# Rounding the feed-forward weights on VectorE and ScalarE instead of GpSimd

### What does this kernel compute?

```python
def _quant_dequant_fp8(x):
    M, K = x.shape
    C = K // CHUNK
    xr = x.reshape(M, C, CHUNK)
    amax = jnp.max(jnp.abs(xr), axis=-1, keepdims=True)
    scale = jnp.maximum(amax, 0.0001) / FP8_MAX
    q = (xr / scale).astype(jnp.float8_e4m3fn)
    deq = q.astype(jnp.float32) * scale
    return deq.reshape(M, K)
...
x = x + jnp.tanh(g_xattn[0]) * _L0_xattn_ref(_layernorm(x, axis=-1), ctx_4096, ctx_4096)
x = x + jnp.tanh(g_ffn[0]) * _L0_ffn_ref(_layernorm(x, axis=-1), L0_ffn_A_w, L0_ffn_B_w, L0_ffn_Wq_w, L0_ffn_keys)
x = x + jnp.tanh(g_xattn[1]) * _L1_xattn_ref(_layernorm(x, axis=-1), ctx_4096, L1_xattn_Wq, L1_xattn_Wk, L1_xattn_Wv, L1_xattn_Wo)
x = x + jnp.tanh(g_ffn[1]) * _L1_ffn_ref(_layernorm(x, axis=-1), L1_ffn_W0, L1_ffn_bias0, L1_ffn_W1, L1_ffn_bias1)
```

### What was edited?

Adding and subtracting the power moves from GpSimd to VectorE, scaling back moves to ScalarE as eight activations of 128x128 a unit. The power is worked out in bf16 from the upper half of each float, in one buffer where there were three. The output buffers no longer share memory with the powers, and are two. On VectorE the two new calls follow `powers` directly; on ScalarE the new call stands ahead of the copies of the same unit. GpSimd keeps its other calls. The other calls keep their order on every engine; the rest of the diff wraps loads and waits into functions.

```diff
-        u_power = take("u_power", [P, RING, 2 * KD, P])
-
-        u_out = carve(place["u_power"], WORK)("u_out", [P, RING, 2, KD * P])
+        u_power = take("u_power", [P, 2 * KD, P], BF16)
+        u_out = take("u_out", [P, 2, 2, KD * P])
...
-                if u >= RING:
-                    dve.wait_ge(prep_stored[r], 16 * (u // RING))
-                dve.tensor_scalar(u_power[:, r, :, :].bitcast(I32), u_scaled[:, r, :, :].bitcast(I32), 0x7F800000,
+                if u:
+                    dve.wait_ge(prep_round, 2 * u)
+                upper = u_scaled[:, r, :, :].bitcast(U16).rearrange("p k (c h) -> p k c h", h=2)[:, :, :, 1]
+                dve.tensor_scalar(u_power[:, :, :].bitcast(U16), upper, 0x7F80,
                                   None, ALU.bitwise_and).then_inc(prep_power, 1)
                 dve.wait_ge(prep_power, 2 * u + 1)
-                dve.tensor_scalar(u_power[:, r, :, :], u_power[:, r, :, :], LOWEST_EXPONENT, ROUNDER,
+                dve.tensor_scalar(u_power[:, :, :], u_power[:, :, :], LOWEST_EXPONENT, ROUNDER,
                                   ALU.max, ALU.mult).then_inc(prep_power, 1)
 
-            def added(pool, u):
+            def added(dve, u):
                 r = u % RING
-                pool.wait_ge(prep_power, 2 * u + 2)
-                pool.tensor_tensor(u_scaled[:, r, :, :], u_scaled[:, r, :, :], u_power[:, r, :, :], ALU.add)\
-                    .then_inc(prep_deq, 1)
...
+                dve.wait_ge(prep_power, 2 * u + 2)
+                dve.tensor_tensor(u_scaled[:, r, :, :], u_scaled[:, r, :, :], u_power[:, :, :], ALU.add)\
+                   .then_inc(prep_round, 1)
...
+            def rounded(dve, u):
                 r = u % RING
...
+                dve.wait_ge(prep_round, 2 * u + 1)
+                dve.tensor_tensor(u_scaled[:, r, :, :], u_scaled[:, r, :, :], u_power[:, :, :], ALU.subtract)\
+                   .then_inc(prep_round, 1)
...
-            def dequantised(pool, u):
+            def dequantised(act, u):
                 r = u % RING
-                pool.wait_ge(prep_deq, 3 * u + 2)
-                pool.tensor_tensor(u_scaled[:, r, :, :], u_scaled[:, r, :, :], spread(u_scale[:, r, :]), ALU.mult)\
-                    .then_inc(prep_deq, 1)
+                act.wait_ge(prep_round, 2 * u + 2)
+                for c in range(2 * KD):
+                    last = act.activation(u_scaled[:, r, c, :], u_scaled[:, r, c, :], ACT.Copy, scale=u_scale[:, r, c:c + 1])
+                last.then_inc(prep_deq, 1)
...
             def turned(act, u, half):
-                r = u % RING
                 act.wait_ge(prep_T, 2 * u + half + 1)
-                act.copy(u_out[:, r, half, :], bank[7][:, :]).then_inc(prep_T_sb, 1)
+                if u >= 2:
+                    act.wait_ge(prep_stored[u % 2], 16 * (u // 2))
+                act.copy(u_out[:, u % 2, half, :], bank[7][:, :]).then_inc(prep_T_sb, 1)
...
@@ the list of GpSimd
             inverse_deviation(pool, "attn", 1)
-            prep.added(pool, 6)
-            prep.rounded(pool, 6)
-            prep.dequantised(pool, 6)
...
@@ the list of ScalarE
             attn_act.keys_rows(act, 1)
+            prep.dequantised(act, 7)
             prep.turned(act, 7, 0)
...
@@ the list of VectorE
             prep.powers(dve, 8)
+            prep.added(dve, 8)
+            prep.rounded(dve, 8)
             attn_dve.weights(dve, 0, 0)
```

More of the change, by code:

```diff
@@ L13 @@
 I32 = mybir.dt.int32
+U16 = mybir.dt.uint16
 F32R = mybir.dt.float32r
@@ L192, in build @@
         raw_loaded = [sem(f"raw_loaded{r}") for r in range(RING)]
-        ctxT_loaded = sem("ctxT_loaded")
+        ctxT_loaded = [sem(f"ctxT_loaded{t}") for t in range(T)]
         stored = sem("stored")
@@ L215, in normalise @@
             dve.wait_ge(invstd[phase], t * 2 + 2)
+            if phase == "mix" and t:
+                dve.wait_ge(mix_spectra, t * 3)
             dve.tensor_scalar(dst, xs[:, t, :], mv[:, t, 0:1], rstd[:, t, 1:2], ALU.subtract, ALU.mult)\
@@ L230, in build @@
         prep_power = sem("prep_power")
+        prep_round = sem("prep_round")
         prep_deq = sem("prep_deq")
@@ L233, in build @@
         prep_T_sb = sem("prep_T_sb")
-        prep_stored = [sem(f"prep_stored{r}") for r in range(RING)]
+        prep_stored = [sem(f"prep_stored{r}") for r in range(2)]
         def spread(a):
@@ L248, in scales @@
                 if u >= RING:
-                    dve.wait_ge(prep_deq, 3 * (u - RING) + 3)
+                    dve.wait_ge(prep_deq, u - RING + 1)
                 dve.tensor_reduce(u_abs[:, r, :], u_raw[:, r, :, :], AX.X, ALU.max, apply_absolute_value=True)\
@@ L299, in turn @@
                 if half == 0:
-                    pe.wait_ge(prep_deq, 3 * u + 3)
+                    pe.wait_ge(prep_deq, u + 1)
                 if 2 * u + half > 0:
@@ L339, in spectra_k @@
                     pe.wait_ge(mix_prod, t * 2)
+                else:
+                    pe.wait_ge(first_tables_loaded, 16)
                 pe.matmul(bank[1][:, :], mat["to64"], ctx_sb[:, t, :], start=True, stop=True).then_inc(mix_spectra, 1)
@@ L351, in correlate @@
                     pe.wait_ge(mix_corr_sb, t)
+                else:
+                    pe.wait_ge(tables_loaded, 32)
                 for c in range(KD):
@@ L408, in w_hat, with tanh_gates @@
                 act.copy(w_hat[:, b, :], bank[5][:, :]).then_inc(mix_w, 1)
+            def tanh_gates(act):
+                act.wait_ge(gates_loaded, 32)
+                act.activation(gates[:, 0:4], gates[:, 0:4], ACT.Tanh).then_inc(gate_ready, 1)
             def corr(act, t):
@@ L464, in update @@
                 dve.wait_ge(mix_back, t * 2 + 2)
+                if t == 0:
+                    dve.wait_ge(gate_ready, 1)
                 dve.scalar_tensor_tensor(out=xs[:, t, :], in0=bank[5][:, :], scalar=gates[:, 0:1],
@@ L494, in route @@
                 pe.wait_ge(moe_nT_sb, t + 1)
+                if t == 0:
+                    pe.wait_ge(low_loaded, 64)
                 for c in range(KD):
@@ L589, in weigh, with gain @@
                    .then_inc(moe_gate, 1)
+            def gain(dve):
+                dve.wait_ge(gate_ready, 1)
+                dve.tensor_scalar(small[:, 0:1], gates[:, 2:3], 2.0, None, ALU.mult).then_inc(consts_ready, 1)
             def update(dve, t):
                 dve.wait_ge(moe_out, t + 1)
+                if t == 0:
+                    dve.wait_ge(consts_ready, 1)
                 dve.scalar_tensor_tensor(out=xs[:, t, :], in0=bank[3][:, :], scalar=small[:, 0:1],
@@ L805, in high_ctx @@
             def high_ctx(act, t):
-                act.wait_ge(ctxT_loaded, t * 16 + 16)
+                act.wait_ge(ctxT_loaded[t], 16)
                 if t:
@@ L1186, in update @@
                 pool.tensor_tensor(xs[:, t, :], xs[:, t, :], f_gated, ALU.add).then_inc(updated["ffn"], 1)
-        W0_AFTER = 11
-        WO_AFTER = 3
         block = ctx_stack.enter_context(nc.Block())
@@ L1207, in low_w1, with raw @@
                   .then_inc(w1_low[g % 2], 1)
-        @block.sync
-        def _(sp):
-            def load_raw(u):
+        class load:
+            def raw(sp, u):
                 if u >= RING:
@@ L1214, in load_raw, with store, tokens @@
                 sp.dma_start(u_raw[:, u % RING, :, :], W01[u]).then_inc(raw_loaded[u % RING], 16)
-            def store(u):
+            def store(sp, u):
                 sp.wait_ge(prep_T_sb, 2 * u + 2)
-                sp.dma_start(dequantised[u], u_out[:, u % RING, :, :]).then_inc(prep_stored[u % RING], 16)
-            def load_x(t):
+                sp.dma_start(dequantised[u], u_out[:, u % 2, :, :]).then_inc(prep_stored[u % 2], 16)
+            def tokens(sp, t):
                 sp.dma_start(xs[:, t, :], x[t * P:(t + 1) * P, :]).then_inc(x_loaded[t], 16)
@@ L1222, in load_x @@
                 sp.dma_start(ctx_sb[:, t, :], ctx[t * P:(t + 1) * P, :]).then_inc(x_loaded[t], 16)
[L1224 to L1243, removed]
-                a, b = GROUPS[g]
-                for r in range(RING):
-                    sp.wait_ge(prep_stored[r], 16 * len(range(r, b, RING)))
@@ L1248, in load_w0, with first_tables, other_tables @@
-            def load_w0(g):
-                a, b = GROUPS[g]
-                stored_units(g)
+            def first_tables(sp):
+                first = columns["to64_swapped"][1]
+                sp.dma_start(tab[:, 0:first], tables[:, 0:first]).then_inc(first_tables_loaded, 16)
+            def other_tables(sp):
+                first = columns["to64_swapped"][1]
+                sp.dma_start(tab[:, first:], tables[:, first:]).then_inc(tables_loaded, 16)
+                sp.dma_start(ident, identity).then_inc(tables_loaded, 16)
@@ new lines, in gate_values, with router_keys, context @@
+            def gate_values(sp):
+                sp.dma_start(gates[:, 0:2], g_xattn.partition_broadcast(P)).then_inc(gates_loaded, 16)
```

(146 more changed lines are left out.)

26 lines of the change are left out of this document (removed).

### What does the profiler show before the change?

The page is one execution under the profiler, slowest core; times in us unless marked ns, Lnnn a source line. Parts: engine busy times, 40 slices in busy tenths (PEclk is TensorE's granted clock), DMA queues, the critical chain, the costliest instruction groups (busy, mean ns, idle before and its releaser), DMA issues.

```text
span 294.5 us, 2894 instructions; the slowest of 8 cores (288.2 to 294.5 us)
## 1 busy us (share of the span) xinstructions
PE 231.4 (79%) x898; PEld 158.3 (54%) x898; DVE 230.1 (78%) x354; ACT 134.6 (46%) x345; POOL 141.2 (48%) x86
## 2 busy tenths in 40 slices
PE   3484399797099899896799989698699755699982
PEld 1052165644065479795578567464267244367761
DVE  1899997988978854899997598959948999717650
ACT  1466256525053243768456737628416544023320
POOL 1089900558805498186384887610605644001153
PEclk9999579799578888887578886768868757769999
DMA  5899821300030179403132210663994000000001
GB/s 164 251 315 347 288 82 47 107 0 0 0 107 2 71 193 328 160 0 108 47 97 72 107 71 2 211 218 112 212 332 131 0 0 0 0 0 2 0 0 71
DMA packets 13858, 31.35 MB, mean 106 GB/s; under 512 B 1682, under 2 KB 1939, under 8 KB 13844
## 3 DMA queue, kind: packets, MB, share of 16 engines
q1 hardware_dynamic: 13844, 31.18, 32.9%
HBM read 23.31 MB, written 7.86 MB: 106 GB/s over the span
## 4 chain that ended last, share of the span: by engine, by line
DVE 46%; PE 33%; DMA 8%; issue 7%; ACT 2%; POOL 1%; SPq 1%; POOLq 0%; DVEq 0%; ACTq 0%
DMA u_raw<-in_W 7%; PE bank L1007 6%; PE bank L680 6%; DVE a_p L899 4%; DVE f_scaled L1165 3%; DVE m_gate L581 3%; DVE prep_small L250 3%; PE bank L1031 3%; PE bank L799 3%; DVE u_power L273 3%; PE bank L772 2%; DVE w_lo L1199 2%; PE bank L307 2%; DVE a_bias L892 2%; PE bank L367 1%
## 5 line engine op out<-in xcount | busy, mean ns | idle before, releaser
L282 POOL TENSOR_TENSOR u_scaled<-u_scaled,u_power 128x1024 f32<-128x1024 f32 x14 | 33.1, 2361 | 40.3 <-DVE u_power L276 40.3
L264 ACT ACTIVATE u_scaled<-u_raw,prep_small 128x128 f32<-128x128 bf16 x112 | 34.2, 389 | 10.9 <-DVE prep_small L256 10.9
L288 POOL TENSOR_TENSOR u_scaled<-u_scaled,u_power 128x1024 f32<-128x1024 f32 x14 | 34.1, 2434 | 0.9
L772 PE MATMUL bank<-wo,a_o 128*128 128x512 f32 x48 | 29.0, 742 | 0.8 <-ACT a_o L861 0.8
L294 POOL TENSOR_TENSOR u_scaled<-u_scaled,prep_small 128x1024 f32<-128x1024 f32 x14 | 28.4, 2028 | 1.0
L313 ACT COPY u_out<-bank 128x512 f32<-128x512 f32 x28 | 16.5, 591 | 26.3 <-PE bank L307 26.2
L1177 POOL TENSOR_TENSOR f_scaled<-f_scaled,small 128x512 f32<-128x512 f32 (+1 forms) x8 | 7.7, 959 | 35.2 <-DVE f_scaled L1165 35.2
L222 POOL TENSOR_TENSOR rstd<-mv,eps_power 128x1 f32<-128x1 f32 x8 | 2.0, 245 | 44.6 <-DVE mv L212 44.6
L250 DVE TENSOR_REDUCE prep_small<-u_raw 128x8 f32<-128x1024 bf16 x14 | 16.9, 1209 | 6.7 <-DMA u_raw<-in_W 6.7
L307 PE MATMUL bank<-ident_sb,u_scaled 128*128 128x128 f32 x112 | 20.4, 314 | 0.8 <-ACT u_out L313 0.7
L273 DVE TENSOR_SCALAR u_power<-u_scaled 128x1024 int32<-128x1024 int32 x14 | 14.1, 1006 | 8.4 <-ACT u_scaled L264 5.4
(11 more groups left out here) (189 smaller groups left out, 616.3 us busy)
## 6 DMA issues: line engine op xcount, KB each, us to landing
dequantised<-u_out SPq DMA_DIRECT2D x14, 512.0 KB, 3.5
w<-dequantised SPq DMA_DIRECT2D x6, 1024.0 KB, 9.3
u_raw<-in_W SPq DMA_DIRECT2D x14, 256.0 KB, 4.2
wqkv<-in_Wqkv SPq DMA_DIRECT2D x1, 3072.0 KB, 25.8
wo<-in_Wo SPq DMA_DIRECT2D x1, 3072.0 KB, 14.5
wqkv<-in_Wqkv SPq DMA_DIRECT2D x1, 1536.0 KB, 15.3
low_a<-in_A SPq DMA_DIRECT2D x1, 1024.0 KB, 14.9
low_b<-in_B SPq DMA_DIRECT2D x1, 1024.0 KB, 17.8
```

The lines of the kernel that those rows point to most:

```text
L264: last = act.activation(u_scaled[:, r, c, :], u_raw[:, r, c, :], ACT.Copy, scale=u_inv[:, r, c:c + 1])
L282: pool.tensor_tensor(u_scaled[:, r, :, :], u_scaled[:, r, :, :], u_power[:, r, :, :], ALU.add)\
L288: pool.tensor_tensor(u_scaled[:, r, :, :], u_scaled[:, r, :, :], u_power[:, r, :, :], ALU.subtract)\
L772: last = pe.matmul(bank[4][:, :], a_o[:, k, :, :], wo[:, k, :], start=(k == 0), stop=(k == WO_CHUNKS - 1))
```

### How fast was the old version?

| | before |
|---|---|
| time, median of 3 executions | 296.82 us (296.15 to 298.25) |
| span of the profiled execution | 294.5 us |
| TensorE busy | 231.4 us (79%) |
| VectorE busy | 230.1 us (78%) |
| ScalarE busy | 134.6 us (46%) |
| GpSimd busy | 141.2 us (48%) |
| the chain that ended last | VectorE 46%, TensorE 33%, DMA 8%, issue 7%, ScalarE 2%, GpSimd 1% |
| VectorE busy within 0 to 200 us of the span | 164.4 us |

### Did it help?

New time over old: 1.053, so slower.

| | before | changed |
|---|---|---|
| time, median of 4 executions | 297.32 us (296.15 to 298.25) | 313.27 us (312.24 to 313.94) |
| ratio to before | | 1.053 (1.045 to 1.060) |
| span of the profiled execution | 294.5 us | 311.3 us |
| VectorE busy | 230.1 us | 210.3 us |
| ScalarE busy | 134.6 us | 167.3 us |

A forecast was written before the change was run, and what follows sets the result against it. The prediction took VectorE to bound the first 190 us, where the preparation runs. VectorE's work changes by 34 + 20 - 33 - 34 = -13 us, about two thirds on the path, -8 us: 289 us, between 280 and 298.

The forecast's parts named there:

- additions and subtractions: On VectorE, for each of 14 units, an addition and a subtraction over 1024 columns, about 1.2 us each: 34 us.
- the new powers: Two power operations on VectorE, in 16 bits from a strided source: 1.0 to 1.9 us a unit, 14 to 27 us.
- old powers: The two power operations on VectorE before the change, 32.6 us over 14 units, taken off as 33 us.
- instructions that GpSimd had held up: VectorE time coming back: about 7 us at L899, 7 at L892, perhaps 2 at L581, some 18 in layer norms, scalings, splits.
- The sum: Change in VectorE's work: 34 + 20 - 33 - 34 = -13 us.
- The path: About two thirds of VectorE's -13 us was taken to lie on the path, in the preparation: -8 us.
- 34 us more, at 46% busy: ScalarE takes on 34 us of additional work while it is 46% busy.
- A unit is ready sooner: In the preparation, a unit is ready about 5 us after its power instead of 7.
- The other side: New VectorE calls ahead of critical ones early, ScalarE's 2.4 us a unit delaying exponentials and copies: 302 us; slower, chance 0.14.

### Why was the prediction wrong?

Forecast were 289 us, in a range from 280 to 298 us, and faster by over 1% with a chance of 0.72. Measured were 313.27 us against 297.32 us, 5.3% slower.

**The main cause is the place of the scaling back in ScalarE's list.** Moved from GpSimd, it stood right in front of the transposes for which TensorE needs it, behind other calls, some of which wait for TensorE themselves (a copy ahead of it in one unit for 7.74 us). Its input had been ready for 16 us on average, and TensorE idled 33.3 us ahead of the 14 units' transposes (0.8 us before). With the same instructions on every engine and only ScalarE's list reordered, so that the 14 calls come earlier, the kernel took 286.6 us where the kernel before took 297.5 us (ratio 0.973); on one chip with the changed kernel, 288.2 us against 312.0 us. The move of the scaling back alone, added to the kernel before, made it 3.7% slower (305.4 us), with 41.5 us of such waits.

**VectorE's work: right in its mechanism, and the saving was larger than forecast.** Forecast were 34 us for the additions and subtractions (34.3 measured), 20 us for the new powers, the middle of a range that no row had for such an operation (15.6), 33 us of old powers gone (32.6), and 34 us given back by instructions that GpSimd had held up. The last is 37 us: VectorE's other work went from 197.5 us (230.1 - 32.6) to 160.4 us (210.3 - 34.3 - 15.6). The sum was -13 us, measured -19.8 us. With the scaling back left on GpSimd and the same instructions on VectorE, VectorE was busy 227.3 us instead of 210.3 us. The mechanism is seen once more in what GpSimd kept: its subtraction of 128x3072 began at 72.91 us and took 6.96 us, and a VectorE operation of only 64 columns, with two inputs in SBUF, began at 73.22 us and took 6.73 us, to 79.95 us against 79.87 us.

```profile
72.91 6.96 POOL L1378 TENSOR_TENSOR wqkv_lo<-wqkv,wqkv_hi 128x3072 fp32r<-128x3072 f32 x1 [0.25 <-ACT wqkv_hi L1385]
```

```profile
73.22 6.73 DVE L593 SCALAR_TENSOR_TENSOR m_gate<-m_left,m_shift 128x64 f32<-128x64 f32 x1
```

These are the timelines of GpSimd and of VectorE in the changed kernel. The Trainium skill states this as a lock in "SBUF — State Buffer", section "SBUF: two separate sides": GpSimd and a VectorE instruction with two SBUF inputs or in a two-port mode exclude each other for a whole instruction. The trace agrees.

**The path: wrong, and this is the step that failed.** The forecast took two thirds of VectorE's saving as a gain, -8 us, as if the path stayed on VectorE, and put ScalarE's additional work at nothing. The path went over to TensorE and ScalarE: VectorE's share of the chain of waits fell from 46% to 17%, ScalarE's rose from 2% to 22%, half of it the moved scaling back. VectorE's 19.8 us less work did not shorten the kernel, since TensorE had the 33.3 us of new idle time.

**ScalarE: costed as an amount, not as a place.** "34 us more, at 46% busy" was right as an amount (34.4 us) and was given no price. "A unit is ready sooner, about 5 us after its power instead of 7" added up durations, as if ScalarE would begin when the input is there. In unit 5 rounding ended at 104.0 us and the scaling back at 122.9 us. GpSimd began the scaling back within 0.1 us of the rounding in 13 of the 14 units of the kernel before; in ScalarE's list other calls stand ahead, in unit 5 a copy that waits for TensorE. Even well placed, ScalarE's share costs about 10 us: with the calls moved ahead the kernel took 286.6 us, with the scaling back left out 276.5 us.

**The other side was named, and taken too lightly.** The prediction said that new calls ahead of critical ones and ScalarE's 2.4 us a unit could make it 302 us, and gave slower a chance of 0.14. It looked for the harm in exponentials and copies that are late; the harm was TensorE waiting for the moved call itself. VectorE's additions are a second, smaller part: without them the changed kernel was still 2.3% slower than before (306.8 us, with a wide interval of 0.7 to 4.0%). Between single cores with the same granted TensorE clock, leaving them out made it 4 to 5 us faster.

**The clock: not in the prediction, and part of the measured size.** The two parts of the change measured alone (+3.7% for the scaling back moved, -1.4% for the rest) do not multiply to +5.3%. They ran on other chips than the change, and the change ran at a lower granted TensorE clock, 0.79 to 0.81 on all cores of its profiled execution. Single cores with a granted clock of 0.86 to 0.88 took 300.6 us on average in the change (only 5 cores), 290.5 us in the kernel before (130), 302.0 us with the scaling back moved alone (20) and 286.8 us with the rest alone (13). There the parts cost 11.5 us and gain 3.7 us, and together the change costs 10.1 us, so they add up to within 2.3 us. At 0.78 to 0.82 the change costs 14.2 us. Whether the change brings the lower clock on, and why the change suffers more from it, stays open.

### What carries over to other kernels?

The idle share of an engine with a hand-written, in-order list is not by itself free capacity: a moved instruction runs when its turn comes, so look in the trace for the moment its input is ready, for the last call in the list that waits ahead of it, and for the engine that needs the result. Work taken from an engine that ran beside the others has to be placed anew, at an idle stretch or a unit ahead of its consumer. And compare a changed kernel also with the version in which its fault is mended, not only with the one before: a gain elsewhere can hide a loss. Here the changed kernel was 1 us behind the one before at 104 us of the trace, and 7 us behind the one with the 14 calls earlier.

### What was not expected of the hardware?

- The power's first step reads every second 16-bit element of the floats, and 1024 of them took 684 ns, no more than the median of 688 ns for whole 32-bit elements in the kernel before; the second step, dense in bf16, took 427 ns against a median of 694 ns.
- TensorE's granted clock moved kernels with the same TensorE instructions by different amounts. Between cores at 0.88 to 0.90 and cores at 0.78 to 0.82 the mean span grew by 11.2 us in the changed kernel (297.1 to 308.3), by 4.7 us in the kernel before (289.4 to 294.1) and by 2.4 us in the kernel with the 14 calls earlier (282.5 to 284.9). TensorE had 44% of the chain of waits in the first, 33% in the second and 22% in the third. That the one follows from the other was not tested.
